# Destination scores spread as three bfloat16 parts, key sums beside the context, first expert weights after the last gather

## The diff under test

The destination scores are cut on VectorE into three bfloat16 parts, each part being what the earlier ones leave (`split_scores`, five chunks of five tiles); the float32 table moves to a place that the ring later takes, so GpSimd's first gather waits for the split too. The one-hots of `spread_scores` become bfloat16, and each of its products of float32 becomes three of bfloat16 that add up in PSUM. In the mix, the values get a column of ones behind each half of 128, so that one product of 129 columns gives the context and the key sums; the context comes out the other way round and is turned by TensorE, once, before the product with the projection. SyncE waits for the last three groups' gathers to land before it issues the first three experts' weights.

```diff
@@ -146,15 +146,16 @@
         h_out = node(2, R * HW)
         wrt_sb = node(KC, R * D)
         wa_sb = node(KC, 2 * R * H)
+        s_dtab = at(node.lo, NT, R * H)
         wrel_sb = node(R, KC, D)
         buf = Region(C0, 49164)
-        s_dtab = buf(NT, R * H)
+        s_parts = buf(NT, 3, R * H, dt=BF16)
         temps_from = buf.lo
         rmask = buf(IT, R, dt=BF16)
         dl_b = buf(2, G // 2, P, dt=BF16)
-        ohT = buf(2, G // 2, P)
+        ohT = buf(2, G // 2, P, dt=BF16)
         oh = buf(3, 4, P)
         tmp_s = buf(G // 2 * H, R)
         s_dst = buf(2, G, H)
@@ -177,21 +178,27 @@
         fac = buf(2, H)
         wmix_sb = buf(KC, 3 * D)
         wp_sb = buf(KC, D)
-        kv_sb = buf(2 * D)
+        kv_sb = buf(2 * D + KC)
         k_pos = buf(D)
-        ctxT = buf(KC, P)
+        ctx_sb = buf(KC, P)
+        ctxT = q_exp = buf(KC, P)
         k_sum = buf(KC, H)
         m_sb = buf(KC, D)
-        q_exp = buf(KC, P)
         q_pos = k_pos.rearrange("p (a n) -> p a n", a=KC)
+        qT_from = buf.lo
         qT = buf(2, KC, P)
+        buf(KC)
         qr = buf(KC, P)
-        kv_of = [kv_sb, qT.rearrange("p q a n -> p (q a n)")]
+        kv_of = [kv_sb, at(qT_from, 2 * D + KC)]
         pos_of = [k_pos, qr.rearrange("p a n -> p (a n)")]
         den_inv = buf(H)
         invT = buf(P)
         temps_to = buf.lo
         head_row = buf(D)
+
+        def values(kv):
+
+            return kv[:, D:].rearrange("p (a w) -> p a w", a=KC)
         tmp = Region(temps_from, temps_to)
...
@@ -467,6 +475,8 @@
             def load_w2(e):
                 sp.dma_start(w2_sb[:, e], w2[:, e]).then_inc(w2_loaded, 16)
+            for n in range(NG - RING, NG):
+                sp.wait_ge(rows_in[n % RING], 16 * G * (n // RING + 1))
             sp.wait_ge(q_made, NT)
             for e in range(3):
                 load_w1(e)
@@ -534,6 +544,7 @@
             pool.wait_ge(idx_ready, 1)
             pool.wait_ge(h_stored[0], 16 * ((NT + 1) // 2))
             pool.wait_ge(h_stored[1], 16 * (NT // 2))
+            pool.wait_ge(scores_split, 5)
             for n in range(NG):
                 for k in range(G):
                     if n >= RING and k % 4 == 0:
@@ -765,8 +776,22 @@
             step(v.memset(lag_keep[0:1], 0.0))
             step(v.memset(both[0:1], 0.0))
             step(v.memset(minus[0:1], -1.0))
+            for kv in kv_of:
+                step(v.memset(values(kv)[:, :, P:], 1.0))
             step.settle()
             dve.sem_inc(lag_clear, 1)
+
+
+            def split_scores(c):
+                dve.wait_ge(stab_copied, 5 * c + 5)
+                raw, parts = s_dtab[:, 5 * c:5 * c + 5], s_parts[:, 5 * c:5 * c + 5]
+                for q in range(3):
+                    step(v.tensor_copy(parts[:, :, q], raw))
+                    step.settle()
+                    if q < 2:
+                        step(v.tensor_tensor(raw, raw, parts[:, :, q], ALU.subtract))
+                        step.settle()
+                dve.sem_inc(scores_split, 1)
             heads = "p (h k) -> p h k"
@@ -862,8 +887,8 @@
                     k = kv_of[beat % 2][:, 0:D]
                     v.scalar_tensor_tensor(out=k, in0=k, scalar=1.0, in1=pos_of[beat % 2], op0=ALU.min, op1=ALU.add).then_inc(kv_ready, 1)
                 if beat == NT:
-                    dve.wait_ge(m_made, 1)
-                    v.tensor_copy(m_sb, psum[:, 7].rearrange("p (a o) -> p a o", a=KC)).then_inc(m_copied, 1)
+                    dve.wait_ge(ctxT_made, 1)
+                    v.tensor_copy(ctxT, psum[:, 7, 0:D].rearrange("p (a n) -> p a n", a=KC)).then_inc(ctxT_copied, 1)
                 t = beat - NT - 1
                 if 0 <= t - 1 < NT:
                     dve.wait_ge(den_made, t)
@@ -886,18 +911,25 @@
                 if beat == NT - 1:
                     dve.wait_ge(ctx_added, NT)
                     for a in range(KC):
-                        step(v.tensor_tensor(ctxT[:, a], psum[:, 5, a * P:(a + 1) * P], bdm[:], ALU.mult))
-                        step(v.tensor_scalar(k_sum[:, a], hmask[:, a], psum[:, 5, D + a:D + a + 1], None, ALU.mult))
+                        lo = a * (P + 2)
+                        step(v.tensor_tensor(ctx_sb[:, a], psum[:, 5, lo:lo + P], bdm[:], ALU.mult))
+                        step(v.tensor_scalar(k_sum[:, a], hmask[:, a], psum[:, 5, lo + P:lo + P + 1], None, ALU.mult))
                     step.settle()
                     dve.sem_inc(ctx_ready, 1)
+                if beat == NT:
+                    dve.wait_ge(m_made, 1)
+                    v.tensor_copy(m_sb, psum[:, 7].rearrange("p (a o) -> p a o", a=KC)).then_inc(m_copied, 1)
                 t = beat - NT - 1
                 if 0 <= t - 2 < NT:
                     dve.wait_ge(mix_made, t - 1)
                     v.tensor_tensor(x_sb[:, t - 2, :], x_sb[:, t - 2, :], psum[:, 7, D:], ALU.add).then_inc(mix_added, 1)
+            for c in range(4):
+                split_scores(c)
             one_hot(0, 0)
             one_hot(0, 1)
+            split_scores(4)
             pick(0, 0)
             pick(0, 1)
             for beat in range(EARLY):
@@ -1278,7 +1310,7 @@
                     kv = kv_of[beat % 2]
                     a_.activation(pos_of[beat % 2], psum[:, 7, 0:D], ACT.Relu)
                     a_.activation(kv[:, 0:D], psum[:, 7, 0:D], ACT.Exp)
-                    a_.copy(kv[:, D:], psum[:, 7, D:]).then_inc(kv_taken, 1)
+                    a_.copy(values(kv)[:, :, 0:P], psum[:, 7, D:].rearrange("p (a e) -> p a e", a=KC)).then_inc(kv_taken, 1)
                 t = beat - NT - 1
                 if 0 <= t < NT:
                     act.wait_ge(q_made, t + 1)
@@ -1445,8 +1477,10 @@
                 if n or half:
                     pe.wait_ge(dst_picked, 2 * n + half)
                 for k in range(G // 2):
-                    last = mm(psum[:, 4, k * R * H:(k + 1) * R * H], ohT[:, half, k],
-                              s_dtab[:, bass.ds(blocks[half * G // 2 + k], 1), :].rearrange("p a s -> p (a s)"))
+                    b = blocks[half * G // 2 + k]
+                    for q in range(3):
+                        last = mm(psum[:, 4, k * R * H:(k + 1) * R * H], ohT[:, half, k],
+                                  s_parts[:, bass.ds(b, 1), q, :].rearrange("p a s -> p (a s)"), q == 0, q == 2)
                 last.then_inc(spread_made, 1)
             def window(n, w, rel):
@@ -1477,8 +1511,8 @@
                     pe.wait_ge(ctx_ready, 1)
                     pe.wait_ge(kv_taken, NT)
                     for a in range(KC):
-                        last = mm(psum[:, 7, a * D:(a + 1) * D], ctxT[:, a], wp_sb[:, a])
-                    last.then_inc(m_made, 1)
+                        last = t_.transpose(psum[:, 7, a * P:(a + 1) * P], ctx_sb[:, a], ident)
+                    last.then_inc(ctxT_made, 1)
                 t = beat - NT - 1
                 if 0 <= t - 2 < NT:
                     pe.wait_ge(invT_copied, t - 1)
@@ -1507,10 +1541,15 @@
                     kv = kv_of[beat % 2]
                     pe.wait_ge(kv_ready, beat + 1)
                     for a in range(KC):
-                        k_a, v_a = kv[0:rows_, a * P:(a + 1) * P], kv[0:rows_, D + a * P:D + (a + 1) * P]
-                        mm(psum[:, 5, a * P:(a + 1) * P], v_a, k_a, False, False, skip_group_check=True)
-                        last = mm(psum[:, 5, D + a:D + a + 1], k_a, ones[0:rows_, 0:1], False, False, skip_group_check=True)
+                        lo = a * (P + 2)
+                        last = mm(psum[:, 5, lo:lo + P + 1], kv[0:rows_, a * P:(a + 1) * P], values(kv)[0:rows_, a],
+                                  False, False, skip_group_check=True)
                     last.then_inc(ctx_added, 1)
+                if beat == NT:
+                    pe.wait_ge(ctxT_copied, 1)
+                    for a in range(KC):
+                        last = mm(psum[:, 7, a * D:(a + 1) * D], ctxT[:, a], wp_sb[:, a])
+                    last.then_inc(m_made, 1)
                 t = beat - NT - 1
                 if 0 <= t - 2 < NT:
                     pe.wait_ge(qr_made, t - 1)
@@ -1527,7 +1566,7 @@
             pe.wait_ge(in_wt, 32)
-            pe.wait_ge(stab_copied, NT)
+            pe.wait_ge(scores_split, 5)
             mm(psum[:, 5, :], zrow[:, 0:P], zrow, True, False, skip_group_check=True)
             blocks = load_values(ENG.PE, blk_tab[:, 0:G], NT - 1)
             spread_scores(0, 0, blocks)
```

More of the change, by code:

```diff
@@ L316, in gps_layer @@
             sem, ("weighed", "oh_made", "sum_made", "sum_added", "slots_copied"))
-        kv_made, kv_taken, kv_ready, ctx_added, ctx_ready, m_made, m_copied = map(
-            sem, ("kv_made", "kv_taken", "kv_ready", "ctx_added", "ctx_ready", "m_made", "m_copied"))
+        kv_made, kv_taken, kv_ready, ctx_added, ctx_ready, ctxT_made, ctxT_copied, m_made, m_copied = map(
+            sem, ("kv_made", "kv_taken", "kv_ready", "ctx_added", "ctx_ready", "ctxT_made", "ctxT_copied", "m_made", "m_copied"))
```

(1 more changed line is left out.)

## What the kernel has to compute

```python
# graph layer: xn is the normalised x, r = 8 relations
h_all = einsum('nf,rof->rno', xn, W).reshape(r, n, h, d)
h_src = h_all[edge_type, src]
h_dst = h_all[edge_type, dst]
scores = einsum('ehd,hd->eh', h_src, attn_src) + einsum('ehd,hd->eh', h_dst, attn_dst)
scores = where(scores > 0, scores, 0.2 * scores)
amax = maximum(segment_max(scores, dst), 0.0)
w = exp(scores - amax[dst])
w = w / (segment_sum(w, dst) + 1e-12)[dst]
gnn = segment_sum(h_src * w[..., None], dst)

# mix: linear attention over all nodes, 8 heads
q, k = elu(q) + 1, elu(k) + 1
k_sum = k.sum(axis=2)
D_inv = 1 / maximum(einsum('bhnd,bhd->bhn', q, k_sum), 1e-6)
context = einsum('bhnd,bhne->bhde', k, v)
mix = (einsum('bhnd,bhde->bhne', q, context) * D_inv) @ Wproj.T + bproj

x = x + gnn + mix
x = x + ffn(layernorm(x))        # 8 experts of 256-1024-256, top 2 of 8 by a router
```

## The kernel as it stood

| | us |
|---|---|
| median of 3 executions (1413.4 to 1419.35) | 1418.67 |
| the profiled execution's own time | 1417.79 |
| its span | 1415.4 |
| PE busy | 1259.0 (89%) |
| PEld busy | 990.8 (70%) |
| DVE busy | 721.2 (51%) |
| ACT busy | 597.0 (42%) |
| POOL busy | 583.9 (41%) |

### Profiler output for the unedited kernel

One profiled execution on the slowest core, in us unless ns is written; L12 is line 12 of the kernel. 1 busy time (PEld: TensorE's weight loads), 2 busy tenths in 40 slices (PEclk: granted clock), 3 DMA queues, 4 the chain that ended last, 5 costly groups with the idle time before them and its releaser, 6 DMA issues.

```text
span 1415.4 us, 23044 instructions
## 1 busy us (share of the span) xinstructions
PE 1259.0 (89%) x7022; PEld 990.8 (70%) x7023; DVE 721.2 (51%) x1684; ACT 597.0 (42%) x1551; POOL 583.9 (41%) x538
## 2 busy tenths in 40 slices
PE   6999989889999899999999754793899999999996
PEld 5444444566676677777777533793899999999996
DVE  6721110267777778888888468700333333333331
ACT  0333333246666656665666362600333333333331
POOL 0000001577777777777777600066122222222222
PEclk9999999999999999999999795555899999999998
DMA  6222342444444544444444518332122222222221
GB/s 231 122 123 121 142 178 123 126 133 131 140 133 130 142 128 134 132 136 133 132 135 130 193 55 328 135 120 92 35 34 37 37 37 37 36 35 37 35 36 23
DMA packets 69287, 154.94 MB, mean 109 GB/s; under 512 B 14797, under 2 KB 41797, under 8 KB 63583
## 3 DMA queue, kind: packets, MB, share of 16 engines
q0 software_dynamic: 30816, 70.11, 20.8%
q1 hardware_dynamic: 38400, 83.92, 16.6%
HBM read 108.03 MB, written 45.95 MB: 109 GB/s over the span
## 4 chain that ended last, share of the span: by engine, by line
PE 47%; POOL 32%; issue 11%; DVE 4%; DMA 4%; ACT 1%; SPq 1%; DVEq 0%; ACTq 0%; POOLq 0%
PE psum L1381 45%; POOL arena L542 28%; POOL expert_rows L557 2%; POOL expert_rows L552 2%; PE psum L1585 1%; PE psum L1625 1%; DMA expert_rows<-arena 1%; DMA arena<-node_rows,idx_i 1%; DMA node_rows<-arena 1%; DMA arena<-in_w_rel 1%; DMA group_first<-arena 1%; DVE arena L981 1%; DVE arena L977 1%; ACT arena L1242 0%; DVE arena L848 0%
## 5 line engine op out<-in xcount | busy, mean ns | idle before, releaser
L1381 PE MATMUL psum<-arena 128*128 (+8 forms) x6411 | 1199.7, 337 | 69.6 <-DVE arena L848 21.3
L1381 PEld LDWEIGHTS psum<-arena 128*128 128x128 f32 (+1 forms) x6411 | 928.4, 198 | 298.9 <-issue 184.3
L542 POOL DMA_INDIRECT arena<-node_rows,idx_i x416 | 427.4, 1027 | 143.3 <-issue 126.1
L566 POOL DMA_INDIRECT out<-arena x56 | 97.7, 1745 | 323.2 <-DVE arena L1203 284.9
L1364 ACT ACTIVATE arena<-psum,arena 128x128 f32<-128x128 f32 x448 | 126.6, 372 | 197.6 <-PE psum L1381 197.4
L1271 ACT COPY arena<-psum 128x792 f32 x104 | 85.2, 819 | 153.8 <-PE psum L1381 153.7
L1200 DVE TENSOR_TENSOR arena<-psum,arena 128x256 f32<-128x256 f32 x56 | 23.8, 425 | 220.4 <-PE psum L1381 220.4
L1265 ACT ACTIVATE arena<-iota_r,ndl 128x128 f32<-128x128 f32 x416 | 132.3, 394 | 0.8 <-issue 0.8
L838 DVE TENSOR_TENSOR arena<-arena 128x1024 f32<-128x1024 f32 x104 | 126.4, 1216 | 2.0 <-ACT arena L1334 2.0
L1250 ACT COPY arena<-psum 128x512 f32<-128x512 f32 x100 | 58.4, 588 | 117.0 <-PE psum L1381 117.0
L1192 DVE TENSOR_SCALAR arena<-arena 128x1024 f32 x112 | 79.7, 754 | 44.1 <-PE psum L1381 26.2
(11 more groups left out here) (230 smaller groups left out, 701.9 us busy)
## 6 DMA issues: line engine op xcount, KB each, us to landing
node_rows<-arena SPq DMA_DIRECT2D x25, 1056.0 KB, 3.9
arena<-in_w SPq DMA_DIRECT2D x16, 1024.0 KB, 9.4
arena<-local_destinations SPq DMA_DIRECT2D x52, 256.0 KB, 3.3
arena<-expert_rows SPq DMA_DIRECT2D x56, 130.0 KB, 2.1
arena<-node_rows,idx_i POOLq DMA_INDIRECT x416
arena<-item_runs SPq DMA_DIRECT2D x26, 128.0 KB
out<-arena SPq DMA_DIRECT2D x1, 3072.0 KB
arena<-in_x SPq DMA_DIRECT2D x4, 640.0 KB, 10.7
```

Of the source, the lines that this page charges most:

```text
L542: g.indirect_dma_start(out=ring[:, place(n, k), :], out_offset=None, in_=h_tab, in_offset=bass.IndirectOffsetOnAxis(ap=idx_i[:, i:i + 1], ...
L566: g.indirect_dma_start(out=out, out_offset=bass.IndirectOffsetOnAxis(ap=tok_u[:, par:par + 1], axis=0), in_=y_out[:, par], in_offset=None, ...
L1381: return t_.matmul(o, lhsT, rhs, start=first, stop=last, **kw)
```

## A guess before measuring

The prediction took GpSimd's stream of gathers, not TensorE, to bound the edge stage. From 1418.7 us it took 3 us for the moved expert weights and 6 us for shorter one-hots: about 1410 us, range 1398 to 1420 us.

## Timing with the edit

The kernel needs nearly the same time, 0.3% more.

The changed kernel takes 1422.74 us (median of 20 executions, 1417.14 to 1426.84); the kernel before takes 1418.46 us (median of 20). The ratio is 1.003, with a 95% interval of 1.0017 to 1.0043: slower by 4.3 us, and outside the range that was forecast. The profiled execution took 1423.99 us.

A forecast was written before the change was run, and what follows sets the result against it.

The forecast's parts named there:

- the gathers bound the stage, and not TensorE: Edge stage: GpSimd's 416 gathers, almost without a gap from 256.2 to 809.1 us, set its length, not TensorE.
- off the path; it only keeps the ring free: Edge stage: taking work from TensorE in key blocks and spread gains no time, only helps should the gathers run faster.
- a shorter one-hot gives back 6 us if the long gathers are those that meet the one-hots: VectorE's 754 ns one-hots, shortened a third or more by bfloat16, return a quarter microsecond in each of 26 groups.
- the split of the scores is done before the last rows are stored, and costs nothing: Start of the gathers: it hangs on the last stored rows; the split should be done by then, counted as nothing.
- the first expert weights meet the last gathers, and that 3 us come back behind them: End of the edge stage: these loads slow a gather (1.95 us) and a landing (6.79 us); moving them returns 3 us.
- The strongest way to the other side: Bfloat16 one-hots hold GpSimd 0.5 us longer in each of 26 groups: 13 us, about 1429 us; over 0.5% slower: 0.09.

## Review

### Why the prediction was wrong

The main cause of the measured 4.3 us: the stream of 416 gathers on GpSimd sets most of the edge stage, a gather that begins while VectorE weighs the rows (1.22 us) is held until the weighing is through, and the change moved the weighings to where they hold the gathers longer. The gathers' sum rose from 427.4 to 435.0 us and the stream from 552.9 to 560.4 us. What gathers take over 0.946 us grew from 20.4 to 37.8 us for those that began under a weighing, and shrank from 13.7 to 3.9 us for all others. With the weighing replaced by a reduction of the same length, with one operand and a small output, the gathers' sum in the changed kernel fell to 399.2 us and the time from 1422.74 to 1395.71 us.

- That the gathers bound the stage, and not TensorE, was right for most of it. GpSimd waited only 1.2 us for the ring in the changed kernel too, and every kernel whose gathers' sum moved by 5 us or more moved in time the same way. In the profile of the changed kernel the chain that ends last runs through TensorE, and no more through gathers, for the last 95 us of the stage.
- That work taken from TensorE is "off the path; it only keeps the ring free" is the step that failed: it put at nothing what the change does to the moment at which VectorE weighs. With the mix's change alone TensorE's blocks got shorter, so that a weighing came 5.99 us after the one ahead of it in place of 6.33; it began 0.22 us before a gather in place of 0.12 us after one, and the gather was held 0.87 us. With this part alone the gathers' sum was 433.1 us and the kernel took 1427.69 us, 8.7 more than the kernel before. With about 0.4 us of VectorE work added ahead of that weighing, which put it 0.18 us behind the gather's start, it took 1422.43 us.
- That a shorter one-hot gives back 6 us if the long gathers are those that meet the one-hots was right for some of them. In the group that the prediction read, two of the three long gathers, 0.98 of their 1.26 us of excess, met weighings. The part that did not lie under weighings fell by 9.8 us in the whole change, more than the term. What the sum has no term for is the weighing: with the change of the scores alone, the excess under the weighings rose by 11.3 us, the rest fell by 10.9, and the kernel took 1418.32 us, as before.
- That the split of the scores is done before the last rows are stored, and costs nothing, was right: in the profile of the changed kernel it ended at 247.73 us, and the first gather began at 257.98.
- That the first expert weights meet the last gathers, and that 3 us come back behind them, was right for the landing, which fell from 6.79 to 2.78 us with that part alone. But the kernel took 1418.97 us, as before (ratio 1.0002, 0.9987 to 1.0016). In that part's profiled execution the last windows of the stage ran at a granted clock of 0.77 in place of 1.00, two of them 3.06 and 4.33 us long in place of 2.37; that this happens in every execution was not shown.
- The strongest way to the other side was named as a bfloat16 one-hot that holds GpSimd longer. It holds it for less; the loss came from the multiplication.
- What stays open: the excess of the gathers under the weighings nearly adds up over the parts (it rose by about 11 us with the scores alone, 6 with the mix alone, 17 together), but the times do not: the medians of the three parts alone lie about 0, 8.7 and 0 us from the kernel before, and that of the whole 4.3. The 3 us by which the mix's loss exceeds its gathers' sum, and the gain behind the gathers in the whole change, were not isolated.

### What to carry to other kernels

Where GpSimd's gathers set a stage and VectorE runs operations that hold them (here a multiplication with both operands in SBUF, and for shorter a one-hot), the length of the stage depends on when the two engines meet, and a change of timing on a third engine can move it by more than the work it saves. Before costing such a change, look up in the timelines what VectorE does when each of the longest gathers begins. What there is to win lies in another form or another place for the long multiplication; no run here has a form that still weighs the rows. A test that adds a little work and makes the kernel faster, or puts in an operation of the same length that does not hold the gathers, tells a matter of timing from a cost.

### What the runs showed of the hardware

- A gather on GpSimd (0.946 us at the median, 0.30 us of issue between two) that begins while a VectorE multiplication with both operands in SBUF runs ends about 0.82 us after the multiplication, where that is later than its usual end: multiplications that ended 1.00, 1.07 and 1.19 us after the gather's start gave gathers of 1.81, 1.89 and 2.00 us. In the changed kernel 63 of the 71 gathers over 1.1 us began so. A multiplication that began 0.12 or 0.18 us after the gather's start held neither that gather nor the next.
- A multiplication of 1.22 us beside a gather every 1.25 us so costs between nothing and 1.06 us, by timing alone. In the fourteenth to the twenty-third group of the kernel before, the same three of the sixteen gathers were long in each group.
- A float32 one-hot (0.75 us, one tensor operand) held gathers that began while it ran, by up to 0.53 us. Gathers that began 0.37 us ahead of one were long too: the thirteenth of each of those ten groups took 1.23 to 1.24 us and ended 0.12 us after the one-hot.
- A VectorE reduction of the same 1024 elements, 1.21 us long, held none of the 85 gathers that began while it ran in the changed kernel: none took over 0.96 us.
